# Row moments of two batches moved from VectorE to ScalarE, and a reordered third expert pair, in a fused decoder layer

**Profile.** One profiled execution on the slowest core, in us unless ns is written; L12 is line 12 of the kernel. 1 busy time (PEld: TensorE's weight loads), 2 busy tenths in 40 slices (PEclk: granted clock), 3 DMA queues, 4 the chain that ended last, 5 costly groups with the idle time before them and its releaser, 6 DMA issues.

```text
span 191.1 us, 4279 instructions
## 1 busy us (share of the span) xinstructions
PE 179.2 (94%) x1296; PEld 137.1 (72%) x1296; DVE 152.4 (80%) x357; ACT 110.2 (58%) x442; POOL 123.9 (65%) x183
## 2 busy tenths in 40 slices
PE   7799999999999999899999999899999999899960
PEld 6566677777777777556666665457999999899950
DVE  0465758688888888995899999999799976996883
ACT  3278989998989897853242000045345783555530
POOL 2032454649494949698879999898554566747540
PEclk9999999999999999999999999999999999999997
DMA  4499930300000004211132332310000000101011
GB/s 128 150 266 373 403 120 5 116 26 2 0 2 3 0 5 115 106 35 52 54 95 90 91 109 87 107 58 0 0 3 0 0 5 2 57 3 48 7 55 55
DMA packets 10900, 13.53 MB, mean 71 GB/s; under 512 B 1536, under 2 KB 9856, under 8 KB 10496
## 3 DMA queue, kind: packets, MB, share of 16 engines
q1 hardware_dynamic: 10224, 13.02, 21.1%
q10 hardware_dynamic: 656, 0.27, 0.6%
HBM read 12.24 MB, written 1.05 MB: 70 GB/s over the span
## 4 chain that ended last, share of the span: by engine, by line
PE 67%; DVE 16%; issue 5%; ACT 3%; DMA 2%; POOL 2%; DVEq 2%; ACTq 0%; POOLq 0%
PE bank L1113 8%; PE bank L1305 8%; PE bank L1121 7%; PE bank L1307 7%; PE bank L1306 7%; DVE z L790 6%; PE bank L1076 6%; PE bank L1177 5%; DVE vT L799 5%; PE bank L1135 5%; PE bank L1156 3%; PE bank L1097 3%; DMA bqk_sb<-in_bqk 2%; ACT probs L289 2%; PE bank L1178 2%
## 5 line engine op out<-in xcount | busy, mean ns | idle before, releaser
L289 ACT ACTIVATE probs<-bank,bound 128x128 f32<-128x128 f32 x128 | 45.5, 383 | 4.7 <-DVE bound L733 4.2
L1177 PE MATMUL bank<-kv,toep_sb 128*128 128x512 f32 x64 | 33.1, 598 | 0.9 <-DVE z L790 0.9
L504 POOL TENSOR_TENSOR kv<-vT,ctx_c 128x512 f32<-128x512 f32 (+1 forms) x32 | 33.5, 1079 | 0.0
L618 POOL TENSOR_TENSOR hT_lo<-probs,hT_hi 128x256 fp32r<-128x256 f32 x32 | 23.4, 741 | 13.8 <-PE bank L1307 7.3
L733 DVE TENSOR_REDUCE bound<-bank 128x4 f32<-128x512 f32 x32 | 20.6, 686 | 12.8 <-PE bank L1113 12.8
L458 POOL TENSOR_TENSOR kM<-kT,const_sb 128x512 f32<-128x512 f32 x15 | 15.8, 1054 | 22.5 <-ACT kT L270 14.9
L289 ACT ACTIVATION_READ_ACCUMULATOR probs<-bank,bound 128x1 f32 x128 | 28.4, 222 | 0.0
L980 DVE SCALAR_TENSOR_TENSOR x_sb<-bank,weight,x_sb 128x256 f32<-128x256 f32 x58 | 24.5, 475 | 4.2 <-PE bank L1307 4.2
L1178 PEld LDWEIGHTS bank<-kv,toep_sb 128*128 128x128 f32 x64 | 12.2, 190 | 15.3 <-issue 15.3
L790 DVE TENSOR_TENSOR z<-bank,ctx_c 128x512 f32<-128x512 f32 x32 | 21.2, 683 | 1.3 <-PE bank L1178 0.3
L410 ACT ACTIVATE probs<-bank 128x256 f32<-128x256 f32 x32 | 12.2, 381 | 16.7 <-PE bank L1307 16.6
(11 more groups left out here) (126 smaller groups left out, 416.3 us busy)
## 6 DMA issues: line engine op xcount, KB each, us to landing
toep_sb<-in_toep SPq DMA_DIRECT2D x32, 128.0 KB, 2.0
ffn_sb<-in_ffnT SPq DMA_DIRECT2D x2, 1024.0 KB, 8.9
xT_sb<-in_xT SPq DMA_DIRECT2D x8, 128.0 KB, 6.5
x_sb<-in_x SPq DMA_DIRECT2D x1, 1024.0 KB, 9.2
ctx_r<-in_ctx_rows SPq DMA_DIRECT2D x1, 1024.0 KB, 11.8
ctx_c<-in_ctx_cols SPq DMA_DIRECT2D x1, 1024.0 KB, 11.6
out<-x SPq DMA_DIRECT2D x7, 128.0 KB, 1.7
w_sb<-in_WT SPq DMA_DIRECT2D x2, 256.0 KB, 4.1
```

The costliest lines, as they stand in the source:

```text
L289: ins = nc.scalar.activation(probs[:, c, t, r * S:(r + 1) * S], ps_heads[c][t][:, r * S:(r + 1) * S], ACT.Exp, bias=bound[:, c, t, r:r + 1 ...
L504: nc.gpsimd.tensor_tensor(kv[:, slot].rearrange("p (m j i) -> p m j i", i=CH, j=CH), at(vT).unsqueeze(2).to_broadcast(shape), at(ctx_c).un ...
L1177: mm(ps_conv[slot][:], near, kv[:, slot], start=True, stop=False)
```

**Starting point.**

| what | value |
|---|---|
| device time, median of 3 runs | 192.79 us (192.57 to 194.32) |
| the profiled execution: its time, its span | 193.14 us, 191.1 us |
| busy share: TensorE, VectorE, ScalarE, GpSimd | 94%, 80%, 58%, 65% |
| granted TensorE clock, mean | 0.993 |
| 100 to 110 us (convolution): TensorE, VectorE, ScalarE, GpSimd busy | 10.00, 9.37, 1.74, 10.00 us |
| 120 to 125 us: the same | 4.14, 4.76, 0.54, 4.03 us |
| 140 to 150 us (experts): the same | 10.00, 9.52, 6.22, 4.85 us |
| 160 to 170 us: the same | 9.27, 9.20, 5.14, 6.22 us |
| one ScalarE pass over 128x256 (`L410`), mean | 381 ns |
| one ScalarE read of an accumulated sum (`L289`), mean | 222 ns |

**Task.**

```python
x = _layernorm(x + attention(x))              # 16 heads of 16, LoRA weights
x = _layernorm(x + long_convolution(x, ctx))  # 16 channel heads, FFT form, gated
x = _layernorm(x + ffn(x))                    # 8 experts of 128, top 4, softmax gate

def _layernorm(x, axis=-1, eps=1e-05):
    m = jnp.mean(x, axis=axis, keepdims=True)
    v = jnp.var(x, axis=axis, keepdims=True)
    return (x - m) / jnp.sqrt(v + eps)
```

**Modification.** Two edits. In the first, ScalarE takes the sum and then the sum of squared deviations of each row of batches 0 and 1 of `x2`, with two scratch passes over each, and scales them to mean and variance; VectorE keeps batches 2 and 3 and waits for `row_var` ahead of the joint `nw_h`. In the second, GpSimd makes the first low part of the third pair (k = 16) ahead of the roots and offsets of the first pair instead of behind them; ScalarE does the first pair's final norm behind relu 18 instead of 17, and the second pair's logarithm ahead of relu 22 instead of 21.

```diff
-ROOT_AT, GUESS_AT = 7, 5
+ROOT_AT, GUESS_AT = 7, 6
...
+            def moments_here():
+
+                spare = lambda u: probs[:, 1, 0, u * D:(u + 1) * D]
+                for u in range(2):
+                    act.wait_ge(x2_summed, u + 1)
+                    nc.scalar.activation(spare(u), x2[:, u], ACT.Identity, accum_out=row_sum[:, u:u + 1]
+                                         ).then_inc(row_summed, 1)
+                act.wait_ge(row_summed, 2)
+                nc.scalar.activation(moments[:, 0:2, 0], row_sum[:], ACT.Identity, scale=1.0 / D).then_inc(row_mean, 1)
+                act.wait_ge(row_mean, 1)
+                for u in range(2):
+                    nc.scalar.activation(spare(u), x2[:, u], ACT.Square, bias=moments[:, u, 0:1], scale=-1.0,
+                                         accum_out=row_sq[:, u:u + 1]).then_inc(row_squared, 1)
+                act.wait_ge(row_squared, 2)
+                nc.scalar.activation(moments[:, 0:2, 1], row_sq[:], ACT.Identity, scale=1.0 / D).then_inc(row_var, 1)
+
+            moments_here()
             log_variance(B, HB)
             guess_root(B, HB)
...
-                if k % E == 1 and k > E + 1:
+                if k in (2 * E + 2, 3 * E + 1):
                     final_norm(k // E - 2)
...
                 split_hidden(k, k % E)
...
-                p = k // E
-                if k % E == (ROOT_AT if p < B // 2 - 1 else LAST_ROOT_AT):
+                p = (k - 1) // E if k <= 2 * E else k // E
+                if k == 2 * E or k > 2 * E and k % E == (ROOT_AT if p < B // 2 - 1 else LAST_ROOT_AT):
                     inverse_roots(B + 1 + p, ROOT_ONE * B + ROOT_MANY * p, 2)
                     final_offsets(p - 1)
...
             dve.wait_ge(x1_ready, B)
-            statistics([x2[:, b] for b in range(HB)])
+            for b in range(2, HB):
+                dve.wait_ge(x2_summed, b + 1)
+                nc.vector.bn_stats(stats[:, b], x2[:, b])
+            dve.drain()
+            for b in range(2, HB):
+                nc.vector.bn_aggr(moments[:, b], stats[:, b])
+            dve.drain()
+            dve.wait_ge(row_var, 1)
+            nc.vector.tensor_scalar(nw_h[:], moments[:, :, 1], EPS, -0.5, ALU.add, ALU.mult).then_inc(var_ready, 1)
             two_heads(1, 6, 2)
```

More of the change, by code:

```diff
@@ L118, in program @@
         offset = sb("offset", [S, HB])
+        row_sum = sb("row_sum", [S, 2])
+        row_sq = sb("row_sq", [S, 2])
         final_offset = sb("final_offset", [S, 2])
@@ L191, in program @@
         mix_done, x2_summed, x2_ready = sem("mix_done"), sem("x2_summed"), sem("x2_ready")
+        row_summed, row_mean, row_squared, row_var = sem("row_summed"), sem("row_mean"), sem("row_squared"), sem("row_var")
         x2T_done, x2T_ready, gate_done, gating, gate_exp = (
```

**Effect.** Run time stayed within half a per cent, down by 0.36%.

The changed kernel takes 192.54 us (median of 20 runs, 192.13 to 193.73) beside 193.07 us for the kernel before in the same runs: ratio 0.9964, 95% interval 0.9951 to 0.9978, or 0.4 to 0.95 us. On the 192.79 us that the forecast started from the ratio gives 192.1 us. The forecast was 191.7 us, a gain of 1.1 us; about 0.7 us came.

A forecast was written before the change was run, and what follows sets the result against it. The prediction took TensorE to bound both places, apart from two waits for VectorE and GpSimd. It summed 192.8 us less 0.6 less 0.5 to 191.7 us, between 190.9 and 192.5 us.

The forecast's parts named there:

- First step: Convolution: halving VectorE's row statistics removes TensorE's 0.9 us wait for the multiply; 0.6 us counted, inherited by the expert stage.
- the products of GpSimd as the next limit: Convolution: GpSimd builds the next products only behind its roots, with 0.58 us idle ahead, so 0.6 of 0.9 us counts.
- That ScalarE is in time: Convolution statistics: ScalarE's moments take about 3 us, ending near 120.2 us, before VectorE needs the variance at about 121.3 us.
- The feared late end: Convolution: ScalarE's dependent passes take twice as long, end near 123 us and hold VectorE about 1.7 us; kernel 194.0 us.
- Second step: Expert stage: step 16's low part ahead of the roots removes TensorE's 0.7 us wait; 0.2 us returns, 0.5 us counted.
- the 0.2 us that were to come back: Expert stage: roots delay the next low part to about 164.6 us, where TensorE wants it at 164.3 us; 0.2 us lost.

**Why the prediction was right in direction and half wrong in its terms.**

**The main cause of the measured gain is the reordering in the expert stage.** With it alone the expert stretch, from GpSimd's first gate differences to VectorE's last norm, shrank from 52.31 to 51.43 us, 0.88 us, and the kernel took 192.30 us beside 193.08 us; with the moments on ScalarE alone it took 193.42 us and gained nothing. The whole change shortened that stretch by 0.61 us, because something that the forecast did not know cost 0.22 to 0.28 us.

**First step, wrong: that halving VectorE's statistics takes TensorE's wait for the multiply away, worth 0.6 us.** It was worth nothing: the convolution stretch, from VectorE's first sums for `x2` in the second half to the first gate differences, took 19.49 us before and 19.48 us after. VectorE finished its statistics about a microsecond earlier, but its next instruction, the scaling of four variances per row, took 1.46 us in place of 0.51 us and ended at 122.56 us, when GpSimd's subtraction of weights ended at 122.53 us. Before the change it had ended at 122.69 us beside 122.65 us. The end was pinned to GpSimd in both, so whatever is saved ahead of it turns into a longer hold. This is shown, not only argued: with the scaling issued as four instructions of one column, they took 0.34 us together while the same subtraction ran, the stretch fell to 18.85 us, and the kernel took 191.87 us. The clue stood in the trace before: 0.51 us for 128x4 beside GpSimd's subtraction, and 0.17 us for the same line over 128x4 at 145.11 us, when GpSimd was idle.

The Trainium skill states such a hold in "SBUF — State Buffer", section "Who interferes with whom": VectorE and GpSimd share a pair of ports, `tensor_scalar` is among the operations that can take it, and "Whoever issues first gets the shared pair for the whole instruction; the other **fully blocks** (not throttle)." The ends above, 0.03 and 0.04 us apart, agree with the block. The recorded starts do not show that the first to issue wins: after the change the scaling is recorded from 121.10 us and the subtraction from 121.27 us, while GpSimd's product ahead of it ran to 121.30 us, and still the scaling lasted to the end of the subtraction. In the Trainium skill's "VectorE: DVE Perf Modes", section "Mode 2×_2P — use both read ports for one tensor", it says that the mode halves an operand along its outermost dimension longer than one, which must be even or match in source and target. Four columns can be halved so, one cannot; the 1.46 us and the 0.34 us agree with that.

As the worth of the wait without the hold, the 0.6 us was well sized: the forecast took the products of GpSimd as the next limit, and with the hold gone 0.63 us came and TensorE still stood 0.40 us, up to when such a product was due.

**That ScalarE is in time, right.** Its moments of the two batches ended at 119.20 us, where 120.2 us had been reckoned and VectorE asked at about 121.1 us. The feared late end, which would have cost 1.7 us, did not come.

**Second step, right in mechanism, too small: that GpSimd's first low part of the third pair, made ahead of the roots, is worth 0.5 us.** It brought 0.88 us. Two terms were mis-sized. The profile's 0.73 us of idle time is counted from the modelled end of the matmul before; the distance of the two starts was 1.01 us instead of 0.12 us, so the stall cost 0.89 us. And the 0.2 us that were to come back on the following low part did not: it started at 163.57 us and not at about 163.9 us, and TensorE shows no wait there; only the next matmul started 0.23 us behind instead of 0.12 us, as it also did behind the stall before.

**Not in the sum: the two new row tensors.** They push every later tile on, by 64 bytes of a partition as reckoned; no trace shows an address. With them the expert step, six matmuls into the hidden layer and six out of it, took 1.427 us in place of 1.400 us at a granted clock of 1.00 in both. With the same instructions and the two tensors placed behind all others it took 1.400 us again, and the expert stretch fell from 51.70 to 51.48 us. The time does not show it: the kernel took 192.29 us, a ratio of 0.9968 to the kernel before, beside 0.9964 for the whole change, so this cost is read from single traces. With the moments alone, where the tensors shift the tiles too, the stretch grew by 0.28 us.

The account: 0.88 us gained, 0.22 to 0.28 us lost to the places of the tiles, nothing from the moments, so about 0.6 us, beside 0.53 us between the medians and 0.4 to 0.95 us by the ratio's interval. That the total came this close was partly luck: 0.6 us too much for the first step stood against 0.4 us too little for the second.

**What to carry to other kernels.**

When a small VectorE instruction is longer than its size explains, compare its end with the end of the GpSimd instruction that runs beside it: if they coincide, taking work off VectorE ahead of it may gain nothing until the hold itself is gone. Here splitting the instruction into single columns removed it; other ways were not tried. Read a matmul stall by the distance of the starts, not by the idle column alone. Try new small tensors behind the operands of the hot matmuls, as helped here, and compare the cadence of these matmuls when only the layout has changed.

**What the runs showed of the hardware that was not expected.**

An instruction over 128x4 elements was held for more than a microsecond by GpSimd's subtraction over 128x512 (1.46 us; 0.17 us for 128x4 with GpSimd idle), while four over 128x1 were not (0.34 us in all).

The rate of matmuls with 256 columns depended on where tiles lie in a partition, in no simple way: a step of twelve took 1.400 us with the tiles in their old places and 1.427 us with two small tensors ahead of the later tiles. In one run each it took 1.420 us with four such tensors and 1.407 us with two ahead of only the hidden parts and the gate tiles. Within a kernel the step repeated to about 0.01 us, and it was the same in all three kernels with the old places and in all three with the two tensors ahead. Which operand and which distance matter stays open.
